# A gated delta-net kernel: its step table written in another total order

**Profiler page.** How to read it: one execution, slowest core, us unless ns; L and a number is a source line. 1 busy time by engine, 2 the same in 40 slices (tenths; PEclk the granted TensorE clock), 3 DMA queues, 4 the chain that set the end, 5 groups by cost and what they waited for, 6 DMA issues and landing times. The chain is left out here.

```text
span 404.8 us, 9179 instructions; the slowest of 8 cores (400.4 to 404.8 us)
## 1 busy us (share of the span) xinstructions
PE 333.0 (82%) x3145; PEld 264.3 (65%) x3145; DVE 319.9 (79%) x820; ACT 279.3 (69%) x784; POOL 230.5 (57%) x338
## 2 busy tenths in 40 slices
...
## 3 DMA queue, kind: packets, MB, share of 16 engines
...
q10 hardware_dynamic: 720, 0.03, 0.1%
...
## 5 line engine op out<-in xcount | busy, mean ns | idle before, releaser
L601 POOL TENSOR_TENSOR gm<-gparts,mle 128x512 fp32r<-128x512 f32 x48 | 50.6, 1074 | 38.5 <-PE ring L1175 37.4
L628 POOL TENSOR_TENSOR laneA<-laneA,laneX 96x30 f32<-96x30 f32 (+14 forms) x120 | 65.2, 544 | 9.4
L625 POOL TENSOR_TENSOR laneX<-laneA 96x30 f32<-96x30 f32 (+14 forms) x120 | 62.4, 520 | 8.9
L910 DVE SCALAR_TENSOR_TENSOR vc<-ring,cvv,vc 128x255 f32<-128x255 f32 (+1 forms) x144 | 58.0, 471 | 2.6 <-ACT vc L746 2.4
L910 DVE SCALAR_TENSOR_TENSOR KQ<-ring,ckq,KQ 128x255 f32<-128x255 f32 (+1 forms) x144 | 57.6, 470 | 0.5 <-DVE yb L1095 0.2
L637 POOL TENSOR_TENSOR rO<-ov,mhalf 128x8 f32<-128x8 f32 x12 | 20.3, 1689 | 58.5 <-DVE ov L1076 58.2
L1013 DVE SCALAR_TENSOR_TENSOR UP<-ring,cj,decays 128x256 f32<-128x256 f32 x96 | 39.5, 476 | 10.7 <-PE ring L1207 7.0
L1088 DVE SCALAR_TENSOR_TENSOR VQ<-VQ,rO,ring 128x128 f32<-128x128 f32 x96 | 26.3, 340 | 17.7 <-POOL rO L637 10.8
L665 ACT ACTIVATE junk<-VQ 128x128 f32<-128x128 f32 x96 | 29.0, 307 | 6.2 <-issue 2.8
L1187 PE MATMUL ring<-xnT,wqk 128*128 128x256 f32 x96 | 28.8, 437 | 4.8 <-DVE KQ L910 4.7
L1224 PE MATMUL ring<-xnT,wv 128*128 128x256 f32 x96 | 27.7, 415 | 5.2 <-ACT decays L712 3.6
...
## 6 DMA issues: line engine op xcount, KB each, us to landing
...
```

What stands on the lines that cost most here:

```text
L601: ins = nc.gpsimd.tensor_tensor(out=gm[:, n, :, :, :], in0=bc(gparts[:, n, :, 2 * a:2 * a + 2].rearrange("p t h -> p h t"), 3, P), in1=mle ...
L625: link(nc.gpsimd.tensor_tensor(t, A[:, 0:m, j:j + 1].broadcast_to([LANES, m, n]), A[:, j:j + 1, j + 1:BLK].broadcast_to([LANES, m, n]), AL ...
L628: link(nc.gpsimd.tensor_tensor(w, w, t, ALU.add))
L910: ins = nc.vector.scalar_tensor_tensor(acc[:, n, s:T], src[:, n * T:n * T + T - s], wt(n)[:, TAPS - 1 - s:TAPS - s], acc[:, n, s:T], ALU.m ...
```

**Starting point.**

- time, median of 3 runs: 404.94 us (404.24 to 410.58)
- the profiled execution: 406.49 us, span of its slowest core 404.8 us
- spans of the 8 cores: 400.4 to 404.8 us
- TensorE (PE) busy: 333.0 us (82%)
- PE busy in tenths, the last 6 of 40 slices (10.1 us each): 5 9 9 9 9 7
- VectorE (DVE) busy: 319.9 us (79%)
- ScalarE (ACT) busy: 279.3 us (69%)
- GpSimd (POOL) busy: 230.5 us (57%)
- mean granted TensorE clock, slowest core: 0.903
- from_lanes<-laneA, issue to landing: 3.8 us median
- out_dram<-yb, issue to landing: 2.5 us median

**Reference program.**

```python
# L = 256 tokens of one batch item, 32 items, HID = 128; NH, DK, DV = 12, 64, 128
xn = _layernorm(x)
q = silu(causal_depthwise_conv(xn @ Wq, conv_q))          # 4 taps; k and v the same way
k = silu(causal_depthwise_conv(xn @ Wk, conv_k))
v = silu(causal_depthwise_conv(xn @ Wv, conv_v))
gk = -exp(A_log) * softplus(xn @ Wgk + dt_bias)
beta = sigmoid(xn @ Wb + b_b)
q = _l2norm(q) * DK ** -0.5;  k = _l2norm(k)              # per head

def step(S, inp):                                         # scanned over the 256 tokens
    qt, kt, vt, bt, gt = inp
    S = S * exp(gt)[..., None, None]
    kv = einsum('bhk,bhkv->bhv', kt, S)
    delta = (vt - kv) * bt[..., None]
    S = S + einsum('bhk,bhv->bhkv', kt, delta)
    return S, einsum('bhk,bhkv->bhv', qt, S)

o = o * rsqrt(mean(o * o, -1) + 1e-5) * g_norm_weight
g = xn @ Wg
attn = (o * g * sigmoid(g)).reshape(b, l, 1536) @ Wo
# feed-forward, with blockwise FP4 quantise-dequantise of both operands of each product
ffn = fp4_linear(silu(fp4_linear(xn, w_gate)) * fp4_linear(xn, w_up), w_down)   # 128 -> 352 -> 128
out = x + attn + ffn
```

**Modification.** Another order of the same steps.

The table holds the same steps in another total order; no function, tile or instruction is changed. On SyncE's queue, the end of item 1's solve was TSTORE, STORE, TFETCH, FETCH; it becomes STORE, TSTORE, FETCH, then the load of item 3's tokens (LN.0.3), then TFETCH. The end of item 3's solve was TSTORE.0.3, YOr.0.1, STORE.0.3, FETCH.0.3, TFETCH.0.3, XR.0.2; it becomes YOr.0.1, XR.0.2, STORE.0.3, TSTORE.0.3, FETCH.0.3, TFETCH.0.3 (YOr stores an item's output, XR loads an item's tokens into the same buffer, for the residual). Item 0's stores and item 2's change places as well. The steps of the other engines are interleaved anew throughout. The diff, cut to the lines that hold SyncE's steps:

```diff
--- before.py
+++ after.py
@@ -55,87 +55,87 @@
 ORDER = """
-    LN.0.0 LN2.0.0 XN.0.0 XNr.0.0 ZB.0.0 XQ0.0.0 XQ0.1.0 ZBr.0.0 ZBe.0.0 QK.0.0 ZBg.0.0 QKr.0.0 LN.0.1 DDg.0.0 XQ.0.0
...
-    QKs.0.1 VPt.1.0 QK.3.1 VP.3.0 DDg.1.1 QK.1.1 QT.0.1 QTr.0.1 LOUT.0.0 QKr.1.1 DD.1.1 DDg.2.1 LLOAD.0.0 QKr.2.1
...
-    VPs.5.0 VP.0.1 VTr.3.0 VT.1.0 QTr.2.1 QT.5.1 TSTORE.0.0 VTr.1.0 DDg.3.1 QT.3.1 QN.2.1 VT.5.0 QT.4.1 QTr.4.1 QTr.3.1
-    FW.2.0 KTr.0.0 STORE.0.0 VT.4.0 VTr.4.0 VTr.5.0 QN.3.1 SSr.0.1 GR.0.1 VP.1.1 QTr.5.1 WT.0.0 WTr.0.0 DD.3.1 CJ.0.1
-    GR.1.1 GRr.1.1 VPr.0.1 GRr.0.1 VPr.1.1 QN.4.1 DDg.4.1 FU.0.0 VP.2.1 GRr.2.1 TFETCH.0.0 FUr.0.0 QN.5.1 DD.4.1 MY.0.0
-    DDr.3.1 SSr.1.1 MY.1.0 GRr.3.1 MYr.0.0 FETCH.0.0 CJ.1.1 VPr.2.1 SSr.2.1 MZ.0.0 DDg.5.1 CJ.2.1 MYr.1.0 MZr.0.0 MY.2.0
...
-    MY2r.1.0 VPs.0.1 MZr.2.0 VPt.2.1 E0r.0.0 VPr.3.1 FUr.1.0 E0.1.0 LN.0.2 VP.4.1 XR.0.0 E0r.1.0 ES.0.0 MX.2.0 VPs.1.1
...
-    E1.0.0 E1r.0.0 VPt.4.1 ES.2.0 VPs.3.1 ESr.2.0 E0.3.0 VTr.0.1 HQ.1.0 LOUT.0.1 E0r.3.0 VP.5.1 LLOAD.0.1 MZ2.2.0 KS.1.0
...
-    XQ.0.1 GP.4.0 E1r.4.0 LN.0.3 AOr.5.0 AO.4.0 GP.3.0 XQr.0.1 LANEP.5.1 VPs.5.1 GPr.0.0 XN.0.2 OG.1.0 AOr.4.0 OG.0.0
...
-    LANEP.6.1 ZBg.0.2 QKr.2.2 LANEP.7.1 OT.3.0 QK.4.2 VP.1.2 FUm.1.1 TSTORE.0.1 OTr.3.0 VTr.5.1 STORE.0.1 OT.4.0
-    TFETCH.0.1 QKr.3.2 GC.0.2 GCr.0.2 QK.5.2 QKt.2.2 QKr.4.2 QKt.3.2 QT.0.2 OTr.4.0 WO.3.0 QTr.0.2 DDg.0.2 QKr.5.2
-    VP.2.2 DD.0.2 OT.5.0 WO.4.0 VPr.1.2 QN.0.2 DDr.0.2 OTr.5.0 QKt.4.2 DDg.1.2 QKs.2.2 FETCH.0.1 QT.1.2 WO.5.0 VP.3.2
-    VPt.1.2 QKs.3.2 DD.1.2 VPr.2.2 MY.0.1 MY.1.1 VPs.0.2 MYr.0.1 VPr.3.2 YOr.0.0 MZ.0.1 QKs.4.2 MYr.1.1 MZr.0.1 MY.2.1
-    QTr.1.2 MZ.1.1 MY2.0.1 QKt.5.2 QT.2.2 MYr.2.1 XR.0.1 MZr.1.1 VPt.3.2 QN.1.2 DDg.2.2 QT.3.2 DD.2.2 MY2r.0.1 SSr.0.2
...
-    KSr.1.1 E1.1.1 GP.3.1 E0r.2.1 AOr.0.1 HQ.1.1 E1r.1.1 AO.1.1 E0.3.1 LOUT.0.2 SQ.0.1 ES.2.1 GP.1.1 AOr.1.1 SQ.1.1
...
-    GPr.1.1 E0r.4.1 XQ0.0.2 KS.3.1 E1r.2.1 E0.5.1 ES.4.1 VT.1.2 KSr.3.1 VPt.4.2 E0r.5.1 E1.3.1 LLOAD.0.2 GP.4.1 AO.2.1
...
-    STORE.0.2 WO.0.1 QN.3.3 VT.4.2 QT.4.3 OG.5.1 VTr.4.2 GRr.2.3 QT.5.3 SSr.1.3 DD.3.3 TSTORE.0.2 DDg.4.3 QTr.4.3 GR.2.3
-    QTr.5.3 GR.3.3 QN.4.3 QN.5.3 DDr.3.3 CJ.1.3 SSr.2.3 TFETCH.0.2 GRr.5.3 GR.4.3 VPr.1.3 DD.4.3 GRr.6.3 FETCH.0.2
...
-    MYr.1.2 GRr.10.3 MY.2.2 MZ.1.2 MZr.0.2 VPs.0.3 GRr.11.3 MY2.0.2 VP.2.3 MYr.2.2 MY2r.0.2 LOUT.0.3 MZr.1.2 MZ.2.2
-    OTr.2.1 LLOAD.0.3 MX.1.2 VP.3.3 MZr.2.2 MZ2r.0.2 E0.0.2 VP.5.3 VPr.2.3 VPr.3.3 HQ.0.2 LANEP.0.3 HQ.1.2 MY2r.1.2
...
-    XQr.0.3 AOr.2.2 ESr.5.2 HT.1.2 E1r.3.2 KS.4.2 LANEP.7.3 SQ.1.2 TSTORE.0.3 KS.5.2 YOr.0.1 KSr.4.2 AO.3.2 SQ.2.2
-    HTr.1.2 STORE.0.3 FETCH.0.3 AOr.3.2 FU.1.3 VTr.3.3 GP.1.2 GPr.1.2 VPs.5.3 E1.4.2 KSr.5.2 KT.1.3 FU.0.3 KTr.1.3
-    FUr.1.3 E1r.4.2 AO.4.2 KT.0.3 GP.0.2 FUr.0.3 GP.2.2 E1.5.2 GPr.0.2 FUm.0.3 OS.0.2 VT.5.3 SQ.3.2 TFETCH.0.3 AOr.4.2
...
-    GPr.3.2 MZ.0.3 MYr.1.3 OS.2.2 MZr.0.3 MY.2.3 MZ.1.3 MYr.2.3 MY2.0.3 MZr.1.3 MY2r.0.3 OG.3.2 XR.0.2 GPr.5.2 MZ.2.3
...
-    YOr.0.2 GP.4.3 GPr.2.3 YO.0.3 SQ.4.3 GPr.5.3 OG.1.3 SQ.5.3 OT.1.3 OG.2.3 OS.2.3 OTr.0.3 GPr.3.3 OG.3.3 WO.0.3 OT.3.3
-    GPr.4.3 OT.2.3 OTr.1.3 OTr.2.3 WO.1.3 OG.4.3 OG.5.3 OTr.3.3 WO.2.3 OT.5.3 OT.4.3 WO.3.3 XR.0.3 OTr.4.3 OTr.5.3
-    WO.4.3 WO.5.3 YOr.0.3
+    LN.0.0 LN2.0.0 XN.0.0 XQ0.0.0 XNr.0.0 QK.0.0 XQ0.1.0 ZB.0.0 ZBr.0.0 QKr.0.0 QK.1.0 QK.2.0 QK.3.0 ZBe.0.0 QKt.0.0
+    LN.0.1 QKs.0.0 QKr.1.0 QK.4.0 XQ.0.0 ZBg.0.0 GC.0.0 LN2.0.1 XN.0.1 QKr.2.0 QKt.2.0 XNr.0.1 GCr.0.0 QKr.3.0 DDg.0.0
...
+    QKr.2.1 ZBg.0.1 LOUT.0.0 QKr.3.1 DDg.0.1 VPs.0.0 VP.2.0 QTr.0.1 DD.0.1 QKt.1.1 FW.0.0 DDg.1.1 VP.5.0 QKs.1.1 QKt.2.1
...
+    VPr.4.0 VPt.2.0 VPs.1.0 VPt.3.0 VPr.5.0 LLOAD.0.0 LANEP.0.0 KT.0.0 VPs.2.0 KT.1.0 VPt.4.0 VT.0.0 QKs.3.1 VPs.3.0
...
+    STORE.0.0 VT.4.0 VTr.0.0 QN.1.1 DDg.3.1 QK.5.1 VTr.4.0 QKr.5.1 FW.2.0 QTr.2.1 VP.1.1 VTr.5.0 VT.2.0 QTr.3.1 QN.2.1
+    VTr.2.0 VP.0.1 QTr.4.1 QN.3.1 TSTORE.0.0 WT.0.0 SSr.0.1 WTr.0.0 FU.0.0 FUr.0.0 GR.1.1 QKt.5.1 VTr.3.0 CJ.0.1 QKs.5.1
...
+    DDg.5.1 DDr.3.1 GRr.2.1 CJ.1.1 TFETCH.0.0 SSr.2.1 DDr.4.1 GR.4.1 MY.0.0 VPt.0.1 DD.5.1 CJ.2.1 MYr.0.0 GRr.4.1
+    VPr.1.1 GRr.5.1 DDr.5.1 MY.1.0 VPr.2.1 FETCH.0.0 GRr.9.1 MZ.0.0 MYr.1.0 GR.3.1 GRr.8.1 GR.5.1 GRr.6.1 GRr.7.1
...
+    VP.3.1 VPt.1.1 MZ2r.0.0 VP.4.1 FU.1.0 E0.0.0 E0.1.0 FUr.1.0 LN.0.2 LOUT.0.1 MX.2.0 E0r.0.0 ES.0.0 E0r.1.0 VPr.3.1
+    LLOAD.0.1 MZ2r.1.0 VPt.2.1 ES.1.0 FUm.1.0 MY2r.2.0 VPs.1.1 ESr.0.0 ESr.1.0 E0.2.0 HQ.0.0 E0.3.0 KS.0.0 HQ.1.0
+    LANEP.0.1 VPr.4.1 E0r.3.0 VPt.3.1 KSr.0.0 KS.1.0 VPs.2.1 E0r.2.0 MZ2.2.0 VT.0.1 MZ2r.2.0 VPt.4.1 XR.0.0 LANEP.1.1
...
+    STORE.0.1 WO.0.0 QKt.1.2 OT.2.0 GPr.5.0 OG.4.0 FU.0.1 QK.2.2 FUr.0.1 OG.5.0 OTr.2.0 VPt.0.2 VT.2.1 QKs.0.2 WO.1.0
...
+    QK.4.2 TSTORE.0.1 OTr.4.0 WO.3.0 QT.0.2 FETCH.0.1 QKr.4.2 VPr.1.2 QTr.0.2 QKt.3.2 QN.0.2 OT.5.0 VP.2.2 DD.0.2
...
+    WO.5.0 VTr.5.1 DD.1.2 QTr.1.2 QKr.5.2 QT.3.2 LN.0.3 TFETCH.0.1 FUm.1.1 MY.0.1 MYr.0.1 DDg.2.2 MY.1.1 MZ.0.1 MZr.0.1
+    QN.1.2 MYr.1.1 VP.3.2 QKt.5.2 YOr.0.0 QT.2.2 QKs.5.2 SSr.0.2 DD.2.2 QTr.3.2 QTr.2.2 MZ.1.1 MY.2.1 DDg.3.2 VPs.0.2
...
+    KSr.1.1 VPs.2.2 HQ.1.1 MZ2.2.1 AOr.0.1 MZ2r.2.1 E1.1.1 E1r.1.1 SQ.0.1 E0.2.1 LOUT.0.2 E0.3.1 HQ.2.1 AO.1.1 GP.0.1
+    E0r.2.1 AOr.1.1 GP.3.1 GP.1.1 SQ.1.1 E0r.3.1 OS.0.1 GPr.0.1 ES.2.1 KT.0.2 ESr.2.1 LLOAD.0.2 ES.3.1 HQ.3.1 ESr.3.1
...
+    QKt.4.3 FUm.0.2 OS.2.1 QN.1.3 DDr.0.3 DD.1.3 OG.5.1 VT.2.2 OT.1.1 QKr.5.3 VP.1.3 DDg.2.3 KT.1.2 XR.0.1 DDr.1.3
...
+    VTr.2.2 SSr.0.3 QN.2.3 VT.4.2 QKt.5.3 OTr.1.1 TSTORE.0.2 GR.0.3 FUm.1.2 VPt.1.3 OT.0.1 DD.3.3 DDg.4.3 CJ.0.3 QKs.5.3
...
+    WO.0.1 STORE.0.2 VTr.5.2 QT.5.3 QT.4.3 DD.4.3 DDg.5.3 TFETCH.0.2 CJ.1.3 GRr.7.3 QTr.5.3 QTr.4.3 GR.4.3 GRr.6.3
+    GRr.4.3 GR.5.3 GRr.5.3 QN.4.3 OT.2.1 QN.5.3 DDr.4.3 DD.5.3 SSr.2.3 DDr.5.3 VPs.0.3 FETCH.0.2 CJ.2.3 VP.2.3 OT.3.1
...
+    LOUT.0.3 WO.1.1 MY2r.1.2 VTr.0.3 E0.0.2 VP.3.3 E0r.0.2 E0.1.2 E0r.1.2 LLOAD.0.3 ES.0.2 ESr.0.2 ES.1.2 OTr.3.1 MX.2.2
...
+    LANEP.5.3 WO.4.1 AO.1.2 GP.4.2 WO.5.1 VPt.5.3 AO.0.2 YOr.0.1 ES.3.2 ES.4.2 VPs.4.3 XQ0.1.3 XQ.0.3 KS.2.2 AOr.0.2
+    ESr.3.2 KS.3.2 KSr.2.2 E1.2.2 VT.1.3 XQr.0.3 LANEP.6.3 XR.0.2 AOr.1.2 E0.5.2 KSr.3.2 FU.0.3 SQ.0.2 VTr.1.3 VPs.5.3
+    HT.1.2 KT.1.3 E0r.5.2 GP.0.2 ESr.4.2 E1.3.2 HTr.1.2 LANEP.7.3 FUr.0.3 E1r.3.2 E1r.2.2 GPr.0.2 STORE.0.3 ES.5.2
...
+    KS.5.2 AOr.3.2 E1.4.2 E1r.4.2 GP.3.2 SQ.2.2 KSr.5.2 OS.0.2 AO.4.2 AOr.4.2 E1.5.2 GP.1.2 TSTORE.0.3 E1r.5.2 AO.5.2
+    SQ.3.2 AOr.5.2 KTr.0.3 SQ.4.2 FETCH.0.3 GP.2.2 FUm.1.3 TFETCH.0.3 YO.0.2 GPr.1.2 VT.5.3 OG.0.2 GPr.2.2 VTr.5.3
...
+    OT.2.3 OTr.1.3 YOr.0.2 WO.0.3 OG.3.3 XR.0.3 WO.1.3 OG.4.3 OT.3.3 OTr.2.3 OTr.3.3 WO.2.3 OG.5.3 OT.4.3 WO.3.3 OT.5.3
+    OTr.4.3 WO.4.3 OTr.5.3 WO.5.3 YOr.0.3
 """
```

More of the change, by code:

```diff
@@ L68 @@
-    QKr.5.1 DD.2.1 VPs.1.0 DDr.2.1 LANEP.1.0 QKt.1.1 QKs.1.1 VPs.2.0 LANEP.2.0 GCr.0.1 DDr.1.1 QKs.2.1 VP.5.0 VPt.4.0
-    VPs.3.0 QT.2.1 VT.0.0 LANEP.3.0 VPr.5.0 QKt.4.1 QKt.3.1 QKs.3.1 VPs.4.0 QKt.5.1 QKs.4.1 LANEP.4.0 VPt.5.0 QT.1.1
-    QTr.1.1 KT.0.0 VT.2.0 VT.3.0 VTr.0.0 LANEP.5.0 QN.1.1 FW.1.0 LANEP.6.0 QKs.5.1 KT.1.0 LANEP.7.0 VTr.2.0 KTr.1.0
-    VPs.5.0 VP.0.1 VTr.3.0 VT.1.0 QTr.2.1 QT.5.1 TSTORE.0.0 VTr.1.0 DDg.3.1 QT.3.1 QN.2.1 VT.5.0 QT.4.1 QTr.4.1 QTr.3.1
-    FW.2.0 KTr.0.0 STORE.0.0 VT.4.0 VTr.4.0 VTr.5.0 QN.3.1 SSr.0.1 GR.0.1 VP.1.1 QTr.5.1 WT.0.0 WTr.0.0 DD.3.1 CJ.0.1
@@ L83 @@
-    AOr.3.0 LANEP.3.1 SQ.2.0 GP.2.0 ES.5.0 ESr.5.0 GP.1.0 OS.0.0 LANEP.4.1 KS.4.0 KS.5.0 VPt.5.1 VTr.3.1 KSr.4.0 KT.1.1
-    HT.1.0 GP.5.0 SQ.3.0 KSr.5.0 HTr.1.0 GPr.2.0 E1.4.0 KTr.1.1 XQ0.1.1 E1.5.0 GP.0.0 GPr.1.0 E1r.5.0 OS.1.0 AO.5.0
-    XQ.0.1 GP.4.0 E1r.4.0 LN.0.3 AOr.5.0 AO.4.0 GP.3.0 XQr.0.1 LANEP.5.1 VPs.5.1 GPr.0.0 XN.0.2 OG.1.0 AOr.4.0 OG.0.0
-    XNr.0.2 GPr.3.0 FU.0.1 OG.2.0 ZB.0.2 QK.0.2 ZBr.0.2 FUr.0.1 SQ.4.0 OT.1.0 QKr.0.2 OG.3.0 QK.1.2 SQ.5.0 OT.0.0
-    OTr.0.0 QKr.1.2 QKt.0.2 GPr.4.0 YO.0.0 VP.0.2 OS.2.0 OTr.1.0 QKs.0.2 GPr.5.0 QKt.1.2 OT.2.0 VPr.0.2 WO.0.0 QK.3.2
@@ L88 @@
-    FUm.0.1 FU.1.1 QKs.1.2 OTr.2.0 FUr.1.1 VT.2.1 ZBe.0.2 WO.1.0 OG.5.0 VTr.2.1 VT.5.1 OG.4.0 VPt.0.2 QK.2.2 WO.2.0
-    LANEP.6.1 ZBg.0.2 QKr.2.2 LANEP.7.1 OT.3.0 QK.4.2 VP.1.2 FUm.1.1 TSTORE.0.1 OTr.3.0 VTr.5.1 STORE.0.1 OT.4.0
-    TFETCH.0.1 QKr.3.2 GC.0.2 GCr.0.2 QK.5.2 QKt.2.2 QKr.4.2 QKt.3.2 QT.0.2 OTr.4.0 WO.3.0 QTr.0.2 DDg.0.2 QKr.5.2
-    VP.2.2 DD.0.2 OT.5.0 WO.4.0 VPr.1.2 QN.0.2 DDr.0.2 OTr.5.0 QKt.4.2 DDg.1.2 QKs.2.2 FETCH.0.1 QT.1.2 WO.5.0 VP.3.2
-    VPt.1.2 QKs.3.2 DD.1.2 VPr.2.2 MY.0.1 MY.1.1 VPs.0.2 MYr.0.1 VPr.3.2 YOr.0.0 MZ.0.1 QKs.4.2 MYr.1.1 MZr.0.1 MY.2.1
@@ L98 @@
-    GRr.7.2 GRr.9.2 GRr.8.2 ESr.1.1 GR.5.2 MY2r.2.1 KS.1.1 GRr.10.2 MZ2.2.1 AO.0.1 MZ2r.1.1 GRr.11.2 MZ2r.2.1 E0.2.1
-    KSr.1.1 E1.1.1 GP.3.1 E0r.2.1 AOr.0.1 HQ.1.1 E1r.1.1 AO.1.1 E0.3.1 LOUT.0.2 SQ.0.1 ES.2.1 GP.1.1 AOr.1.1 SQ.1.1
-    HQ.2.1 ESr.2.1 E0r.3.1 KS.2.1 ES.3.1 VP.4.2 OS.0.1 VPs.1.2 HQ.3.1 KSr.2.1 GPr.3.1 ESr.3.1 E0.4.1 VPr.4.2 E1.2.1
-    GPr.1.1 E0r.4.1 XQ0.0.2 KS.3.1 E1r.2.1 E0.5.1 ES.4.1 VT.1.2 KSr.3.1 VPt.4.2 E0r.5.1 E1.3.1 LLOAD.0.2 GP.4.1 AO.2.1
```

(31 more changed lines are left out.)

60 lines of the change are left out of this document (50 added, 10 removed).

**Forecast.** The prediction saw no single bound, with VectorE setting the pace in the middle; 404.9 - 3.0 (item 3's store) - 1.0 (item 0's front) + 0.5 (item 1's fetch) = 401.4 us, range 395 to 408 us.

**Outcome.** The kernel now needs 1.1% less time.

The kernel with the new order took 399.38 us (median of 4 runs, 398.83 to 400.14), the kernel before, on the same chip, 404.59 us. The ratio is 0.9886, with a 95% interval of 0.9849 to 0.9923, so the change made the kernel faster by 1.1%. In some executions the cores of one die run slower, whatever the kernel; the ratios here leave those out and are not quite the quotients of the medians. The spans of the cores of the kernel after were 394.0 to 398.4 us.

The account below looks back on a forecast made before the run.

Parts of the forecast that it names:

- The store of item 3's result ahead of the transposed one: Item 3's hand-over from the solve: plain store issued first, transposed fetches end 3.0 us earlier, cutting TensorE's 3.63 us idle wait.
- Item 0's front part: Before item 0's solve: less other work ahead of its lanes may start the solve 1 or 2 us sooner; 1 us counted.
- Item 1's transposed fetch behind the plain ones: Item 1's transposed blocks fetched some 3 us later, mostly under TensorE's other work; 0.5 us counted as lost.
- The way to a slower kernel: SyncE's in-order queue: late item 1 output and reload, or a later solve start, delay the end, giving about 410 us.

**Why the total was right and the terms were not.**

**The main cause of the measured outcome** is the new order between 101 and 130 us, and there, as the waits show it, that of TensorE's queue. Before, all but the first of item 1's key-query products stood behind a decay product that waited 4.53 us for GpSimd, which was copying out item 0's lanes, and most of them also behind item 0's joining product, which waited 2.74 us for a fetch. VectorE, which evicts them, stood idle for 6.8 us (4.8 to 9.9 us over the 8 cores), and item 1's blocks went to their solve (the DMAs called LOUT) at 129.62 us. The new order puts the second of the six ahead of the decay product and two more ahead of item 0's joining; VectorE waits 0.4 us (0.4 to 1.5), and the blocks go at 122.19 us. With the new order only up to that point and the old one behind it, the kernel had the ratio 0.9879 (0.9809 to 0.9948) to the kernel before; with the whole change 0.9886 (0.9849 to 0.9923); with the old order up to there and the new one behind it 0.9976 (0.9943 to 1.0009). These kernels exchange the order of all engines at once; TensorE's alone was not exchanged, so its part rests on the waits.

**The total: right.** The forecast was 401.4 us, 3.5 us less than before; the change measured 399.38 us, and 404.59 x (1 - 0.9886) = 4.6 us less. That the sum came this near is luck: its largest term earned nothing here, and a term put at 1.0 us hid one of nearly 5.

**The store of item 3's result ahead of the transposed one, 3.0 us: a real cost in the old order, but not what this change earned.** That move alone, made in the kernel before, gave 2.3 us (ratio 0.9943, 0.9903 to 0.9983), and TensorE's first joining product came 11.5 us behind the end of the solve instead of 13.9. But taking that move out of the kernel after lost nothing that the runs resolve: 399.73 us and a ratio of 0.9846 (0.9793 to 0.9898) without it, 399.38 us and 0.9886 (0.9849 to 0.9923) with it, each to the kernel before on its own chip. The hand-over did get shorter: the transposed fetches were issued by 8.5 us behind the end of the solve instead of 11.9. The step that failed here is the assumption that TensorE has just the work of before ahead of that product. In the new order item 3's solve ends 7.0 us earlier and TensorE still has item 2's work to do: it is busy 16.63 of the 18 us behind the end of the solve, where before it was busy 11.20 of 18 (336 to 354 us). The joining product therefore starts 6.0 us earlier, not 10. TensorE has the same set of steps ahead of that product in both tables, and the tail behind it is the same, 54.35 and 53.99 us.

**Item 0's front part, 1.0 us by an earlier solve: the step that failed most.** The forecast had less work ahead of item 0's lanes and so an earlier solve. Over the 8 cores the blocks do go to the lanes 1.3 us earlier (55.7 to 54.4 us; on the slowest cores 56.58 and 56.60), but the solve ends 0.4 us later (100.8 to 101.1; on the slowest cores 2.0 us later). What was taken away ahead of the lanes was put into the solve, on the same engine: GpSimd is busy 3.2 us less ahead of them (23.84 to 20.64 us) and 2.7 us more from there to the end of the solve (35.97 to 38.70); these are the slowest cores, and the others lie within 0.4 us of them. The gain came behind that solve, where the forecast had looked only at VectorE's busy share from 60 to 100 us (38.96 of 40 us, and 38.96 of 40 again after) and not at the 28 us behind. With only that stretch (from the end of item 0's solve to the writing out of item 1's blocks) in the new order, these blocks went 6.7 us earlier and the kernel gained 3.1 us (ratio 0.9924, 0.9884 to 0.9964). With everything up to there in the new order it gained 4.9 us (406.55 x (1 - 0.9879), and 2.1 to 7.8 by the interval), where the forecast had 1.0.

**Item 1's transposed fetch behind the plain ones, 0.5 us lost: not seen.** From the end of item 1's solve to the start of the transposed fetches it is 6.4 us (174.14 to 180.55) against 5.2 us before (180.45 to 185.61), 1.3 us later rather than 3. TensorE has no wait on them on the slowest core. Before, it waited 3.6 us there for the plain fetches (L1295), and after, that wait is not in the list; what that alone is worth was not measured.

**The way to a slower kernel, through item 1's output and reload ahead of item 3's store: did not come.** They went out at 318.54 and 320.40 us, 9 us ahead of the store at 329.53.

**What stays open:** the order of TensorE's key-query products alone was not tried. Nor is it known whether the later half of the new order loses something: with the old order up to item 1's blocks it gives 1.0 us (0.9976, with 1 inside its interval), where the store move that it holds gives 2.3 us in the old order, and the two intervals overlap. In that kernel TensorE was full ahead of the joining product (13.90 of 14 us), so the earlier fetches had nothing to shorten; which steps brought TensorE there late was not taken apart. The old later half with the store moved, behind the new front, was the fastest of the kernels that ran (ratio 0.9804, 0.9758 to 0.985, 398.33 us).
